# Routing chain cut by a plan, last weight tile merged, scans spread over 602 slots, delta and dx repeated by way of DRAM

## The edit

- The scans start at slot 70 and end at slot 672 (74 and 664).
- The up rows of the last tile go into the unused half of its gate tile: one product gives both, silu reads partitions 0 to 63 and writes 64 to 127, and the down product uses 64 rows.
- The pieces of the routing chain are laid by a table of step lengths and of what VectorE has left in each macro step; preparation starts earlier, and its steps lie in other slots. Logits get a tile of their own.
- The Newton step of each reciprocal root (three VectorE operations) becomes four GpSimd operations, after the second term of a macro step.
- Delta and dx are stored once to DRAM each and come back by 4 loads each, whose source repeats its 32 rows four times, in place of 16 copies each.

```diff
-FIRST_SLOT, LAST_SLOT = 74, 664
+FIRST_SLOT, LAST_SLOT = 70, 672
...
-PARTS = (((0, 0, 3, True),), ((0, 3, 7, True),), ((0, 7, 12, True), (2, 12, 13, False), (3, 13, 14, False)),
-         ((0, 14, 16, True), (2, 16, 17, False), (3, 17, 18, False)), ((0, 18, 20, True),), ((0, 20, 23, True),))
...
-    _at = max((_j - 1) * TILES + {1: 7, 2: 0}.get(_j, -4), MIXED_AT[_blk] + 2 if _layer else 0)
-    _at = prepare_at(product_at(_at), _j, MEAN)
-    _at = prepare_at(product_at(_at + 2), _j, VAR)
-    _exp = prepare_at(exponentials_at(_at + 1), _j, RSTD)
...
+    if not _last:
+        ROUTED[_j] = next(s for s in range(_j * TILES - 4, 0, -1) if s not in TAKEN and
+                          IN_MACRO.get(s, (0, 2, 5))[1:] in ((2, 4), (2, 5)))
+        TAKEN.add(put(PREPARE, ROUTED[_j], _j, ROWS_OUT))
+    _at = max(SPLITS[_j - 1] + 3, ROUTED[_j - 1] - 10, 7, MIXED_AT[_blk] + 2 if _layer else 0)
+    _at = put(PREPARE, product_at(_at), _j, MEAN)
+    _at = put(PREPARE, product_at(_at + (2 if _j < NJOBS - 2 else 1)), _j, VAR)
+    _exp = put(PREPARE, exponentials_at(max(_at + 1, ROUTED[_j - 1] - 2)), _j, RSTD)
+    SCORED[_j] = put(PREPARE, _exp + 3, _j, TANH)
+    _at = longer(put(PREPARE, product_at(_exp + 2), _j, SCALE), 70)
+    SPLITS[_j] = put(PREPARE, max(_at + 3, (_j - 1) * TILES + 1), _j, SPLIT)
+    longer((_j + 1) * TILES + LAG - 1, 68)
...
+for _slot, _part in enumerate(LAST_PARTS, SCORED[NJOBS - 1]):
+    _at = put(PREPARE, _slot, NJOBS - 1, ROUTE, *_part, False)
+ROUTED[NJOBS - 1] = put(PREPARE, product_at(_at + 2), NJOBS - 1, ROWS_OUT)
...
-        _steps[CONV] = _steps[TAP] + 1
+        _steps[CONV] = next(s for s in range(_steps[TAP] + 1, SLOTS) if IN_MACRO[s][1:] in ((3, 5), (4, 5)))
...
+ROUTE_LENGTHS = [43, 20, 20, *[26] * 4, *[22] * 4, 22, 40, 60, 20, 42, 65, 90, 44, 42, 18, 18, 43]
+NO_PORT = (12, 13, 16, 17)
+
+
+def room(m):
+    n = macro_start(m + 1) - macro_start(m)
+    own = sum(s in TAKEN for s in range(macro_start(m), macro_start(m + 1)))
+    return 147 * n + 95 * own - 650 - LENGTH_ON_DVE.get(m, 0)
+
+
+def pieces(first, last, share):
+
+
+    laid, at = [], 0
+    for m in range(MACROS):
+        n = macro_start(m + 1) - macro_start(m)
+        left = share * room(m)
+        for behind, most in ((0, 100 * max(1, share)), (3, 140 if n == 5 or share > 1 else 0)):
+            end, most = at, min(left, most if first <= macro_start(m) + behind <= last else 0)
+            while end < ROUTE_STEPS and sum(ROUTE_LENGTHS[at:end + 1]) <= most:
+                end += 1
+            if end > at:
+                laid.append((macro_start(m) + behind, at, end))
+                left -= sum(ROUTE_LENGTHS[at:end])
+                at = end
+    return laid if at == ROUTE_STEPS else None
+
+
+for _j in range(1, NJOBS - 1):
+    if _j == 1:
+        _laid = [(18 + 4 * k, *_part) for k, _part in enumerate(LAST_PARTS)]
+    elif _j == 2:
+        _laid = [(SCORED[2] + 3 + 3 * k, *_part) for k, _part in enumerate(
+            ((0, 3), (3, 7), (7, 12), (12, 14), (14, 16), (16, 18), (18, 20), (20, 23)))]
+    else:
+        _laid = next(filter(None, (pieces(SCORED[_j] + 1, ROUTED[_j] - 2, share / 20) for share in range(8, 200))))
+    for _at, *_part in _laid:
+        put(PREPARE, _at, _j, ROUTE, *_part, not all(k in NO_PORT for k in range(*_part)))
+    assert _laid[-1][0] < ROUTED[_j] < _j * TILES - 2
...
             def replicate(n):
+
+                cols = slice(n * BLK, (n + 1) * BLK)
+                sp.wait_ge(s_dl, n + 1)
+                sp.dma_start(delta_rows[:, cols], m_sq[:, :]).then_inc(s_dlst, 16)
+                sp.wait_ge(s_dx, n + 1)
+                sp.dma_start(dx_rows[:, cols], m_cent[:, :]).then_inc(s_dxst, 16)
                 if n >= 2:
                     sp.wait_ge(s_scan, WAYS * SETS * (n - 1))
-                sp.wait_ge(s_dl, n + 1)
-                for c in range(WAYS):
-                    for s in range(WAYS):
-                        sp.dma_start(rep[n % 2][c][s * CH:(s + 1) * CH, :], m_sq[c * CH:(c + 1) * CH, :])\
-                            .then_inc(s_rep[n % 2], 16)
-                sp.wait_ge(s_dx, n + 1)
-                for c in range(WAYS):
-                    for s in range(WAYS):
-                        sp.dma_start(rep[n % 2][WAYS + c][s * CH:(s + 1) * CH, :], m_cent[c * CH:(c + 1) * CH, :])\
-                            .then_inc(s_rep_x[n % 2][c], 16)
+                for first, rows, stored, done in ((0, delta_rows, s_dlst, [s_rep[n % 2]] * WAYS),
+                                                  (WAYS, dx_rows, s_dxst, s_rep_x[n % 2])):
+                    sp.wait_ge(stored, 16 * (n + 1))
+                    for c in range(WAYS):
+                        src = rows[c * CH:(c + 1) * CH, cols].unsqueeze(0).broadcast_to([WAYS, CH, BLK])
+                        sp.dma_start(rep[n % 2][first + c], src).then_inc(done[c], 16)
...
-                for w, name, ready in ((wg, "g", s_g), (wu, "u", s_u)):
+                for w, name, ready in ((wg, "g", s_g), (wu, "u", s_u))[0:2 if i < TILES - 1 else 1]:
...
-                mm(Y_FFN, wd[:, i * P:(i + 1) * P], hid[:, t % H_RING * BLK:(t % H_RING + 1) * BLK],
+                rows = slice(0 if i < TILES - 1 else P // 2, P)
+                mm(Y_FFN, wd[rows, i * P:(i + 1) * P], hid[rows, t % H_RING * BLK:(t % H_RING + 1) * BLK],
...
-                        act.wait_ge(s_rep[(n - 1) % 2], 16 * WAYS * WAYS * ((n - 1) // 2 + 1))
-                        for c in range(WAYS):
-                            act.wait_ge(s_rep_x[(n - 1) % 2][c], 16 * WAYS * ((n - 1) // 2 + 1))
+                        act.wait_ge(s_dlst, 16 * n)
+                        act.wait_ge(s_dxst, 16 * n)
...
-                act.activation(silu_g[:, t % S_RING * BLK:(t % S_RING + 1) * BLK], bank[:, at(("g", t)), :], ACT.Silu,
+                to, of = (slice(0, P), slice(0, P)) if t % TILES < TILES - 1 else (slice(P // 2, P), slice(0, P // 2))
+                act.activation(silu_g[to, t % S_RING * BLK:(t % S_RING + 1) * BLK], bank[of, at(("g", t)), :], ACT.Silu,
                                scale=1.0 / WS).then_inc(s_silu, 1)
...
+                both = i == TILES - 1
+                rows = slice(P // 2 if both else 0, P)
                 dve.wait_ge(s_silu, t + 1)
-                dve.wait_ge(s_u, t + 1)
+                if not both:
+                    dve.wait_ge(s_u, t - j + 1)
                 if t >= H_RING:
                     dve.wait_ge(s_dn, t - H_RING + 1)
-                dve.scalar_tensor_tensor(hid[:, t % H_RING * BLK:(t % H_RING + 1) * BLK], bank[:, at(("u", t)), :],
+                dve.scalar_tensor_tensor(hid[rows, t % H_RING * BLK:(t % H_RING + 1) * BLK],
+                                         bank[rows, at(("g" if both else "u", t)), :],
                                          1.0 / WS if i < ROUTED_TILES else 1.0,
-                                         silu_g[:, t % S_RING * BLK:(t % S_RING + 1) * BLK], ALU.mult, ALU.mult)\
+                                         silu_g[rows, t % S_RING * BLK:(t % S_RING + 1) * BLK], ALU.mult, ALU.mult)\
                     .then_inc(s_prod, 1)
...
-            def newton(log, to, v, guessed, stepped, done, count):
-                dve.wait_ge(guessed, count)
-                dve.tensor_tensor(log[:, :], to[:, :], to[:, :], ALU.mult).then_inc(stepped, 1)
-                dve.wait_ge(stepped, 2 * count - 1)
-                dve.scalar_tensor_tensor(log[:, :], log[:, :], -0.5, v[:, :], ALU.mult, ALU.mult).then_inc(stepped, 1)
-                dve.wait_ge(stepped, 2 * count)
-                dve.scalar_tensor_tensor(to[:, :], log[:, :], 1.5, to[:, :], ALU.add, ALU.mult).then_inc(done, 1)
...
+            def newton(log, to, v, guessed, stepped, done, count):
+                pool.wait_ge(guessed, count)
+                pool.tensor_tensor(log[:, :], to[:, :], to[:, :], ALU.mult).then_inc(stepped, 1)
+                pool.wait_ge(stepped, 3 * count - 2)
+                pool.tensor_tensor(log[:, :], log[:, :], v[:, :], ALU.mult).then_inc(stepped, 1)
+                pool.wait_ge(stepped, 3 * count - 1)
+                pool.tensor_scalar(log[:, :], log[:, :], -0.5, 1.5, ALU.mult, ALU.add).then_inc(stepped, 1)
+                pool.wait_ge(stepped, 3 * count)
+                pool.tensor_tensor(to[:, :], log[:, :], to[:, :], ALU.mult).then_inc(done, 1)
+
             def prepare(j, step, *part):
+                if step == RSTD:
+                    newton(f_log, f_rstd, f_var, s_guess, s_newton, s_rstd, j + 1)
...
+    last, half = (TILES - 1) * P, P // 2
+    wg[last + half:] = wu[last:last + half]
+    wd[last + half:], wd[last:last + half] = wd[last:last + half].copy(), 0.0
```

More of the change, by code:

```diff
@@ L89, in exponentials_at, with put, longer @@
     return min(s for s in EXPONENTIALS if s >= slot)
-SKIPS, MIXES = {}, {}
+PREPARE, MIXER, SKIPS, MIXES = {}, {}, {}, {}
+LENGTH_ON_DVE = {}
+PRODUCTS = {}
+def put(table, slot, *what):
+    table.setdefault(slot, []).append(what)
+    return slot
```

(89 more changed lines are left out.)

## What the kernel has to compute

```python
x = x + 0.5 * ffn(layernorm(x))
x = x + mixer(layernorm(x))
x = x + 0.5 * ffn(layernorm(x))          # the same weights again

def ffn(x):                               # 64 experts of 88, and a shared MLP of 176
    score = sigmoid(x @ gate_w.T)
    rw = 2.5 * normalised score of the best 8 experts out of the best 4 of 8 groups, else 0
    routed = sum over e of rw[:, e] * ((silu(x @ Wg[e].T) * (x @ Wu[e].T)) @ Wd[e].T)
    return routed + (silu(x @ Sg.T) * (x @ Su.T)) @ Sd.T

def mixer(x):
    left, right = split(x @ W_up + b_up)
    x = silu(causal_conv3(left))
    delta = softplus(x @ W_delta + b_delta)
    B, C = x @ W_B + b_B, x @ W_C + b_C
    h[t] = exp(delta[t] * A) * h[t-1] + delta[t] * B[t] * x[t]    # 128 channels x 64 states
    y = sum over states of h * C + D_skip * x
    return (y * silu(right)) @ W_down + b_down
```

## Baseline

| | |
|---|---|
| median of 3 runs | 2017.19 us (2014.99 to 2018.11) |
| profiled execution | 2020.74 us, span 2019.0 us |
| granted TensorE clock, mean | 0.995 |
| TensorE busy | 1921.7 us (95%) |
| VectorE busy | 1682.1 us (83%) |
| GpSimd busy | 1615.6 us (80%) |
| ScalarE busy | 1240.4 us (61%) |

### Its profile

One profiled execution on the slowest core, in us unless ns is written; L12 is line 12 of the kernel. 1 busy time (PEld: TensorE's weight loads), 2 busy tenths in 40 slices (PEclk: granted clock), 3 DMA queues, 4 the chain that ended last, 5 costly groups with the idle time before them and its releaser, 6 DMA issues. The chain is left out here.

```text
span 2019.0 us, 25745 instructions
## 1 busy us (share of the span) xinstructions
PE 1921.7 (95%) x7936; PEld 823.9 (41%) x7936; DVE 1682.1 (83%) x2625; ACT 1240.4 (61%) x1867; POOL 1615.6 (80%) x1527
## 2 busy tenths in 40 slices
PE   6999998989999999999999999999999999999999
PEld 3444343434434434344344433433434334334444
DVE  4635889899998898999999999899998999987533
ACT  4435676766766667666666766676657666664322
POOL 3646888898888888888888989788898898888454
PEclk9999999999999999999999999999999999999999
DMA  6001100210020002100110012000200121010000
GB/s 243 1 1 37 37 22 21 66 24 22 17 65 25 22 21 60 36 22 21 42 52 19 22 37 53 27 22 22 63 25 18 32 63 27 22 29 8 1 6 6
DMA packets 43337, 68.45 MB, mean 34 GB/s; under 512 B 13632, under 2 KB 14400, under 8 KB 42816
## 3 DMA queue, kind: packets, MB, share of 16 engines
q1 hardware_dynamic: 43200, 66.82, 12.2%
HBM read 45.80 MB, written 4.19 MB: 25 GB/s over the span
## 5 line engine op out<-in xcount | busy, mean ns | idle before, releaser
L989 POOL TENSOR_TENSOR hid<-hid,rw 128x512 f32<-128x512 f32 x704 | 894.7, 1283 | 178.5 <-DVE hid L870 143.8
L699 ACT ACTIVATE silu_g<-bank 128x512 f32<-128x512 f32 x736 | 426.5, 597 | 630.4 <-PE bank L431 620.3
L431 PE MATMUL bank<-hid,wd 128*128 128x512 f32 x1472 | 757.7, 599 | 9.0 <-POOL hid L989 8.0
L1000 POOL TENSOR_TENSOR arena<-arena 128x512 f32<-128x512 f32 x512 | 653.8, 1278 | 125.8 <-DVE arena L898 52.4
L870 DVE SCALAR_TENSOR_TENSOR hid<-bank,silu_g 128x512 f32<-128x512 f32 x736 | 489.5, 681 | 253.7 <-PE bank L431 160.1
L431 PE MATMUL bank<-xh,wu_high 128*128 128x512 f16 x1472 | 440.4, 381 | 60.3 <-DVE hid L870 57.0
L431 PE MATMUL bank<-xh,wg_high 128*128 128x512 f16 x1472 | 441.6, 382 | 12.5 <-ACT silu_g L699 9.0
L888 DVE TENSOR_TENSOR bank<-bank,arena 128x512 f32<-128x512 f32 x512 | 355.3, 694 | 28.6 <-PE bank L431 22.9
L898 DVE TENSOR_TENSOR_SCAN arena<-arena,carry,bank 128x512 f32<-128x512 f32 x256 | 327.7, 1280 | 9.0
L431 PEld LDWEIGHTS bank<-hid,wd 128*128 128x128 f32 x1472 | 274.6, 191 | 144.2 <-issue 37.8
L692 ACT ACTIVATE arena<-arena,a_neg 128x512 f32<-128x512 f32 x512 | 327.5, 711 | 1.2
(11 more groups left out here) (100 smaller groups left out, 843.9 us busy)
## 6 DMA issues: line engine op xcount, KB each, us to landing
arena<-bc_rows SPq DMA_DIRECT2D x512, 64.0 KB, 2.1
arena<-m_sq SPq DMA_DIRECT2D x128, 64.0 KB, 2.0
arena<-m_cent SPq DMA_DIRECT2D x128, 64.0 KB, 2.0
arena<-weights_in SPq DMA_DIRECT2D x11, 512.0 KB, 11.2
wd<-wd_in SPq DMA_DIRECT2D x2, 1472.0 KB, 12.3
bc_rows<-bc_sb SPq DMA_DIRECT2D x8, 256.0 KB, 2.3
out<-x SPq DMA_DIRECT2D x8, 256.0 KB, 2.1
x<-x_in SPq DMA_DIRECT2D x1, 1792.0 KB, 20.0
```

The costliest lines, as they stand in the source:

```text
L431: return pe.matmul(dst, lhsT, rhs, start=start, stop=stop)
L699: act.activation(silu_g[:, t % S_RING * BLK:(t % S_RING + 1) * BLK], bank[:, at(("g", t)), :], ACT.Silu, scale=1.0 / WS).then_inc(s_silu, 1)
L989: pool.tensor_tensor(h, h, rw[:, j % 2 * BLK:(j % 2 + 1) * BLK], ALU.mult).then_inc(s_hid, 1)
L1000: pool.tensor_tensor(s, s, c_row[u % C_RING], ALU.mult).then_inc(s_term, 1)
```

## A guess before measuring

The prediction took TensorE's own work to set the pace within the scans. From 2017 us it took 10 (merged tile) and 26 (waits on VectorE) and added 2 (last job): 1983 us, 1952 to 2008 in 8 cases of 10.

## Measured

New time over old: 1.0074, so slower.

| | before | changed |
|---|---|---|
| median | 2016.68 us (4 runs) | 2032.1 us (4 runs, 2029.35 to 2033.09) |
| ratio | | 1.0074, 95% interval 1.006 to 1.0088 |
| span of the profiled execution | 2019.0 us | 2029.6 us |
| TensorE / VectorE / GpSimd busy | 1921.7 / 1682.1 / 1615.6 us | 1920.6 / 1671.4 / 1633.7 us |

The account below looks back on a forecast made before the run.

Parts of the forecast that it names:

- The stores to DRAM and loads from it: Delta and dx going through DRAM: acting once in 16 macro steps, they were counted as nothing.
- The merged tile: Last tile of each job: one up product of 0.65 us saved per job, 16 x 0.65 = 10 us.
- The plan and the 602 scan slots: Inside the scans: with Newton's steps off VectorE, they take back about 26 of 57 us that TensorE waits for VectorE's product.
- The last job's rows: At the last job, prepared later: its rows come only at its first slot, charged 2 us.
- The way to the other side: In 23 preparations, spread products wait 2.1 us each for Newton's steps on GpSimd: 48 us against 34 gained, 2031 us; slower 0.08.
- Starting the scans at slot 70: Scans get 602 slots, not 590: twelve more of 2.16 us, 26 us of PE-bound time that can hide VectorE's work.

## Looking back

### Why the prediction was wrong

The main cause of the measured outcome: the eight loads per block that bring delta and dx back from DRAM repeat their 32 rows in an outermost dimension of four, and so run on about four of the 16 DMA engines (busy share 0.26, 101 GB/s at their fastest). With the same trip through DRAM and the same bytes, but 32 plain loads of 32 rows, the kernel took 1995.8 us in place of 2032.1; put alone into the kernel before, the repeating loads made it 32 us slower (2050.51 against 2018.35). They cost at the starts of the eight blocks, which hold the whole of the difference from the plain loads (35.6 us in the traces), and in two ways. At the blocks the rows of C are issued behind loads that are still moving: GpSimd waited 64.1 us for them against 23.3 in the kernel before and 16.3 with plain loads, its hidden rows came late, and TensorE waited 27.3 us for GpSimd against 8.0 and 3.4. And at the first block the first decays wait 9.81 us for delta, ScalarE can give no silu, TensorE stands 12.69 us and comes back at a granted clock of 0.50. Of this second way the repeating loads have only a part: with plain loads the two waits are still 4.58 and 7.46 us, since the scans start four slots earlier than before.

- *The stores to DRAM and loads from it count as nothing, since they act once in 16 macro steps.* This is the step that failed: the repeating form of the loads alone cost 36 us, of the 49 between the forecast of 1983 us and the measured 2032.1. The step counted how seldom the loads come, and not how wide each one runs nor what stands behind it in the queue. The trip itself is harmless: with plain loads over the same way the kernel was 14 us faster than with copies inside SBUF (2009.77).
- *The merged tile saves 16 x 0.65 = 10 us.* The mechanism is right where TensorE sets the pace: a last-tile pitch of 4.31 us became 3.66. But alone it gave 5.5 us, because seven of the first fifteen jobs won next to nothing; in six of them ScalarE ran its decays there, and the next silu came no earlier (in the first of them 7.94 us from silu to silu before, 7.93 merged). The term was taken as if all 16 tiles were TensorE's.
- *The plan and the 602 scan slots take back about 26 of 57 us of waits on VectorE's product.* That wait fell by 26.7 us, to 30.3, as forecast. But the whole of the change without the repeating form of its loads gains 22 us (1995.8 against 2017.89) where the sum has 34: besides the merged tile and the last job, with the plain loads the first decays still wait 4.58 us for delta at slot 70, and the first scan steps (slots 66 to 80) take 7.5 us longer than in the kernel before. How much of the gain is the plan's, the slots' or Newton's was not tried.
- *The last job's rows come late and cost 2 us.* Right in kind, too small: TensorE waited 2.33 us for the routing chain at the first slot of the last job, and slots 688 to 700 took 4.0 us longer than before, 5.6 with the plain loads.
- *The way to the other side: Newton's steps on GpSimd make the spread products wait, 2031 us.* The time is near the measured one and the mechanism is not it: TensorE waited 4.0 us in all for both kinds of reciprocal roots, 2.0 of them once at the start.
- *Starting the scans at slot 70*, which the sum takes as a gain alone, has a cost that it leaves out. With copies inside SBUF, the kernel that starts at slot 74 was 21.4 us ahead over the slots where the first two blocks begin (66 to 80, 133 to 155), but lost most of it elsewhere, where its tables differ, and was 4 us better in all (2005.84 against 2009.77). With the repeating loads and slot 74 the first decays' wait for delta fell from 9.81 to 1.23 us, yet the kernel took 2040.9 us. How start and tables share this stays open.

### What to carry to other kernels

Fewer DMA instructions are not cheaper when each runs on fewer engines (here 8 loads a block cost 36 us more than 32): read the busy share of the DMA engines while the transfer runs, and try the same bytes without the repeat outermost, even if that takes several instructions. Price a load also by what is issued behind it on the same queue: here GpSimd waited 9.94 us at one block for a row of 64 KB behind such loads. When a tile's work is taken away, look at the pitch of just those slots: only where the engine that does less sets that pitch does the time come back.

### What the hardware showed that was not expected

SyncE's issue of the second four repeating loads took 10.45 us where the first four took 2.51 (8.93 to 11.65 against 2.25 to 2.51 over the eight blocks), as if the issue were held while earlier loads are under way; no run tests that.

Loads of 32 rows from DRAM were issued every 0.46 us (16 in 7.30) and copies of the same size inside SBUF every 0.63 (16 in 10.09), and moved 141 against 100 GB/s; a packet of 2 KB took a median of 84 ns against 144. The kernel with the trip through DRAM was 14 us faster than the one that copies in place. The traces of the two lie 9.0 us apart, nearly all of it where the first two blocks begin (5.9 and 3.1 us); that the rate is the whole reason is not shown.
